# Causal attention on one Trainium2 chip: two head pairs on separate 64-row groups, two key tiles per exponential, masks off TensorE

## What was changed

The four heads of a group become two pairs. A pair lies on 64 rows of the array, each pair with its own 64 rows and with its own PSUM bank for the result. The maxima pass takes 64 queries of one pair and 512 keys per matmul, in a ring of three single banks; before it took 32 queries of four heads and up to 1024 keys in a ring of two double banks. A score slot holds two key tiles and takes four matmuls and one exponential. The causal mask of the maxima is added on VectorE within the maximum (tensor_tensor_reduce); that of the scores is a pair of GpSimd selections after the exponential (cut). The token order is shifted so that the same edge holds on each core. The negated maxima are added into QB on all 128 rows. The key copies into KP are twice as many, of half the size, and wait for a memset of all rows of KP. GpSimd's queue now follows the planner as well: splits of w12 and h1 stand between the cuts, and the splits of h2 come after the layer norm's roots.

```diff
-MB = 2
+MB = 4
 MQ = MB * STEP
 HMT = P // MQ
 MKEYS = MQ * CORES
-PIECE = 1024
+PAIR_COLS = PAIR * STEP
+KPS = 2
...
-PRING = 8
-SRING = 3
+PRING = 5
+SRING = 2
+MRING = 3
...
+    return [("max", u, t, c, p) for t in range(HMT * j, HMT * (j + 1)) for c in range(t + 1) for p in range(PAIRS_G)]
...
+    def fill(until):
+        nonlocal halves
+        cost = 1.49 if halves % 2 == 0 else 1.28
+        while halves < W12_HALVES + H1_HALVES and max(t["pool"], halves_from) + cost <= until:
+            t["pool"] = max(t["pool"], halves_from) + cost
+            pool.append(("half", halves))
+            halves += 1
+            cost = 1.49 if halves % 2 == 0 else 1.28
+
+    def moments(end):
+        nonlocal rstds
+        fill(end)
+        t["pool"] = max(t["pool"], end + hop) + 0.6
+        pool.append(("rstd", rstds))
+        rstds += 1
+        return t["pool"] + hop
...
+    pool += [("rstd", rstds), ("rstd", rstds + 1)] + [("half", n) for n in range(halves, HALVES)] + [("rstd", rstds + 2)]
...
-                    _, _, t, k0, keys = e
+                    _, _, t, c, p = e
                     g = ORDER[u][0]
-                    if g == 0:
-                        pe.wait_ge(kp0_ones, 1)
-                    else:
-                        pe.wait_ge(kp_ones, g)
-                    for i in range((k0 + keys + KEYS_LOAD[g] - 1) // KEYS_LOAD[g]):
-                        pe.wait_ge(kp_loaded[g][i], 16 * 3)
-                    for at in range(0, keys, CH):
-                        width = min(CH, keys - at)
-                        diagonal = k0 + at + width == MKEYS * (t + 1)
-                        queries = QB[:, g, t * MB:(t + 1) * MB, :, :].rearrange("p b h i -> p (b h i)")
-                        last = nc.tensor.matmul(tile[:, at:at + width], queries, KP[:, g, k0 + at:k0 + at + width],
-                                                start=True, stop=not diagonal)
-                        if diagonal:
-                            last = nc.tensor.matmul(tile[:, at + width - MKEYS:at + width], identb, maskb[:, 0:MKEYS],
-                                                    start=False, stop=True)
+                    pe.wait_ge(kp_loaded[g][c * CH // KEYS_LOAD[g]], 16 * 6)
+                    rows = slice(HALF * p, HALF * (p + 1))
+                    queries = QB[rows, g, t * MB:(t + 1) * MB, :, :].rearrange("p b h i -> p (b h i)")
+                    last = nc.tensor.matmul(tile, queries, KP[rows, g, c * CH:(c + 1) * CH], start=True, stop=True)
                 elif kind == "neg":
 
-                    if ORDER[u][1]:
-                        pe.wait_ge(m_ready, sum(j for _, j in ORDER[:u + 1]))
-                    else:
-                        pe.wait_ge(ring_used, RING_INDEX[pieces(u)[-1]] + 1)
+                    pe.wait_ge(m_ready, u + 1)
                     for t in range(HMT):
-                        last = nc.tensor.matmul(tile[0:NEG_ROW + 1, t * P:(t + 1) * P], mx[:, u % 2, t, :], identr[:, :],
-                                                start=True, stop=True)
+                        for p in range(PAIRS_G):
+                            last = nc.tensor.matmul(tile[:, t * P:(t + 1) * P], mx[:, t, P * p:P * (p + 1)],
+                                                    identr[:, :], start=(p == 0), stop=(p == PAIRS_G - 1))
...
-                b, blocks = first_block(j, kt), blocks_of(j, kt)
-                diagonal = b == kt
-                out = PS[:, SBANK + s % SRING, 0:blocks * HG * STEP]
-                last = nc.tensor.matmul(out, KP[:, g, kt * P:(kt + 1) * P],
-                                        QB[:, g, b:b + blocks, :, :].rearrange("p b h i -> p (b h i)"),
-                                        start=True, stop=not diagonal)
-                if diagonal:
-                    last = nc.tensor.matmul(out[:, 0:HG * STEP], identb, maskb[:, MKEYS:MKEYS + HG * STEP],
-                                            start=False, stop=True)
+                b, blocks = first_block(j, kp), blocks_of(j, kp)
+                for i in range(KPS):
+                    kt = KPS * kp + i
+                    for p in range(PAIRS_G):
+                        rows = slice(HALF * p, HALF * (p + 1))
+                        at = i * HBLOCKS * PAIR_COLS
+                        last = nc.tensor.matmul(PS[:, SBANK + PAIRS_G * (s % SRING) + p, at:at + blocks * PAIR_COLS],
+                                                KP[rows, g, kt * P:(kt + 1) * P],
+                                                QB[rows, g, b:b + blocks, :, :].rearrange("p b h i -> p (b h i)"),
+                                                start=True, stop=True)
                 last.then_inc(st_ready, 1)
 
             def weighted(s):
-                u, g, j, kt = STEPS[s]
+                u, g, j, kp = SLOTS[s]
                 pe.wait_ge(exp_done, s + 1)
+                if s in CUT_INDEX:
+                    pe.wait_ge(cut_done, KPS * (CUT_INDEX[s] + 1))
                 if s == 0:
-                    pe.wait_ge(v_ones, 1)
-                elif kt == 0:
+                    pe.wait_ge(v_ones, 2)
+                elif kp == 0:
                     pe.wait_ge(o_copied, u)
-                q0 = P - STEP * blocks_of(j, kt)
-                for h in range(HG):
-                    last = nc.tensor.matmul(PS[SLOT * h:SLOT * h + VW, OB, q0:P], V[:, kt, g * HG + h, :],
-                                            PR[:, s % PRING, h, q0:P], start=(kt == 0), stop=(kt == key_tiles(j) - 1))
+                for i in range(KPS):
+                    kt, skip = KPS * kp + i, i if on_diagonal(j, kp) else 0
+                    blocks = blocks_of(j, kp)
+                    q0 = P - STEP * (blocks - skip)
+                    for h in range(HG):
+                        at = i * HBLOCKS
+                        weights = PR[:, s % PRING, h // PAIR, at + skip:at + blocks,
+                                     STEP * (h % PAIR):STEP * (h % PAIR + 1)]
+                        last = nc.tensor.matmul(PS[SLOT * h:SLOT * h + VW, OB, q0:P], V[:, kt, g * HG + h, :], weights,
+                                                start=(kt == 0), stop=(kt == HBLOCKS * (j + 1) - 1))
...
-                nc.scalar.activation(PR[:, s % PRING, :, q0:P].rearrange("p h (b i) -> p b h i", i=STEP),
-                                     PS[:, SBANK + s % SRING, 0:blocks * HG * STEP].rearrange(
-                                         "p (b h i) -> p b h i", h=HG, i=STEP), ACT.Exp).then_inc(exp_done, 1)
+                width = PAIR_COLS * blocks_of(j, kp)
+                bank = SBANK + PAIRS_G * (s % SRING)
+                nc.scalar.activation(
+                    PR[:, s % PRING, :, :, :].rearrange("p m (k b) c -> p (m k) (b c)", k=KPS)[:, :, 0:width],
+                    PS[:, bank:bank + PAIRS_G, :].rearrange("p m (k n) -> p (m k) n", k=KPS)[:, :, 0:width],
+                    ACT.Exp).then_inc(exp_done, 1)
 
...
+                for row, part in copies:
+                    for p in range(PAIRS_G):
+                        to, own = HALF * p + row, QUAD * g + ROW16 * p
+                        sp.dma_start(KP[to:to + ROW16, g, cols].bitcast(f32),
+                                     part[own:own + ROW16, cols].bitcast(f32)).then_inc(kp_loaded[g][i], 16)
...
+            def cut(s):
+
+                u, g, j, kp = SLOTS[s]
+                pool.wait_ge(exp_done, s + 1)
+                for i in range(KPS):
+                    edge = PR[:, s % PRING, :, i * (HBLOCKS + 1), :].rearrange("p m (h i) -> p m h i", h=PAIR)
+                    nc.gpsimd.affine_select(out=edge, in_=edge, pattern=[[0, PAIRS_G], [0, PAIR], [CORES, STEP]],
+                                            base=CORES - 1, channel_multiplier=-1, compare_op=ALU.is_ge,
+                                            fill=0.0).then_inc(cut_done, 1)
...
                 tile = ring_tile(n)
+                if kind == "max":
+                    _, u, t, c, p = e
+                    j, at = ORDER[u][1], t % HMT
+                    dve.wait_ge(ring_ready, n + 1)
+                    dst = mpart[:, u, at, p, c:c + 1]
+                    if c == t:
+                        if n:
+                            dve.wait_ge(ring_used, n)
+                        nc.vector.tensor_tensor_reduce(added[:, :], tile, maskb[:, :], 1.0, LOWEST,
+                                                       ALU.add, ALU.max, dst).then_inc(ring_used, 1)
+                    else:
+                        nc.vector.tensor_reduce(dst, tile, AX.X, ALU.max).then_inc(ring_used, 1)
+                    if e == pieces(u)[-1]:
+                        dve.wait_ge(ring_used, n + 1)
+                        to = mx[:, :, :].rearrange("p t (m r) -> p t m r", m=PAIRS_G)[:, :, :, NEG_ROW]
+                        nc.vector.tensor_reduce(to, mpart[:, u, :, :, 0:HMT * (j + 1)], AX.X,
+                                                ALU.max).then_inc(m_ready, 1)
...
                     g, j = ORDER[e[1]]
```

(126 more changed lines are left out.)

196 lines of the change are left out of this document (102 added, 94 removed).

## What the kernel has to compute

```python
# x: (1, 2048, 128), H = 16, D = 8
q, k, v = (layernorm(x) @ W.T + b, split in heads)      # three weights
q, k = rope(q), rope(k)
scores = einsum('bhqd,bhkd->bhqk', q, k) / sqrt(D)
scores = scores + triu(-inf, k=1)                       # causal
out = einsum('bhqk,bhkd->bhqd', softmax(scores), v)
x = x + layernorm(out @ Wo.T + bo)
n = layernorm(x)
h = silu(tlin(n, w1)) * tlin(n, w2)                     # tlin(x, w) = (x @ w.T) * s, hidden width 512
h = gelu(tlin(h, h1)); h = gelu(tlin(h, h2))
x = x + layernorm(tlin(h, w3))
```

## Where the time went without the edit

| what | value |
|---|---|
| median of 3 runs | 146.4 us (143.84 to 147.59) |
| span of the profiled execution, slowest core | 145.2 us |
| spans of the 8 cores in it | 139.5 to 145.2 us |
| PE busy / PE weight loads busy | 121.2 us (83%) / 85.6 us (59%) |
| DVE / ACT / POOL busy | 88.4 us (61%) / 71.7 us (49%) / 50.0 us (34%) |
| exponentials on ACT | 96, 40.5 us |
| row maxima on DVE | 32 groups of 31.5 us and 16 of 13.0 us |

### Its profile

One profiled execution on the slowest core, in us unless ns is written; L12 is line 12 of the kernel. 1 busy time (PEld: TensorE's weight loads), 2 busy tenths in 40 slices (PEclk: granted clock), 3 DMA queues, 4 the chain that ended last, 5 costly groups with the idle time before them and its releaser, 6 DMA issues.

```text
span 145.2 us, 3395 instructions; the slowest of 8 cores (139.5 to 145.2 us)
## 1 busy us (share of the span) xinstructions
PE 121.2 (83%) x1333; PEld 85.6 (59%) x1333; DVE 88.4 (61%) x191; ACT 71.7 (49%) x167; POOL 50.0 (34%) x48
## 2 busy tenths in 40 slices
PE   6518279687888799999999999999999875999950
PEld 2113045356746455676687676777777642999940
DVE  4480495589688876875777677675535335533123
ACT  3223071957842146628627837853746640668210
POOL 8741053204920007999999930000003002000010
PEclk9995955999999968999999999999999999999998
DMA  4889994022499889800000000000000000000001
GB/s 114 153 101 238 229 228 112 0 54 55 96 213 207 190 217 348 274 5 0 5 0 5 0 2 5 0 5 0 7 0 5 0 5 2 0 0 0 0 5 36
DMA packets 7714, 10.58 MB, mean 73 GB/s; under 512 B 849, under 2 KB 4434, under 8 KB 7698
## 3 DMA queue, kind: packets, MB, share of 16 engines
q1 hardware_dynamic: 7698, 10.36, 29.6%
HBM read 7.07 MB, written 0.13 MB: 50 GB/s over the span
## 4 chain that ended last, share of the span: by engine, by line
PE 55%; issue 16%; DVE 12%; DMA 8%; ACT 3%; SPq 3%; POOL 1%; POOLq 1%; DVEq 0%; ACTq 0%
PE PS L565 15%; PE PS L518 13%; PE PS L582 11%; DMA X<-in_x 8%; DVE mpart L965 4%; PE PS L457 4%; PE PS L530 3%; PE PS L521 2%; PE PS L569 2%; ACT XN L668 1%; PE PS L431 1%; DVE mx L965 1%; DVE QB L973 1%; PE PS L535 1%; SPq L347 1%
## 5 line engine op out<-in xcount | busy, mean ns | idle before, releaser
L722 ACT ACTIVATE PR<-PS 128x512 f32<-128x512 f32 (+3 forms) x96 | 40.5, 477 | 33.5 <-PE PS L569 25.6
L965 DVE TENSOR_REDUCE mpart<-PS 128x1 f32<-128x1024 f32 (+3 forms) x32 | 31.5, 1020 | 8.2 <-PE PS L518 7.9
L565 PE MATMUL PS<-QB,KP 128*128 128x512 f32 (+3 forms) x96 | 32.8, 405 | 0.0
L518 PE MATMUL PS<-KP,QB 128*128 128x512 f32 (+1 forms) x80 | 27.0, 418 | 2.1 <-DVE mpart L965 0.8
L819 POOL TENSOR_TENSOR rstd<-var,nhalf 128x1 f32<-128x1 f32 (+1 forms) x5 | 2.9, 587 | 53.9 <-DVE var L924 53.9
L582 PE MATMUL PS<-PR,V 128*9 128x128 f32 (+7 forms) x768 | 20.9, 242 | 0.3 <-ACT PR L722 0.3
L565 PEld LDWEIGHTS PS<-QB,KP 128*128 128x128 f32 x96 | 18.4, 202 | 1.3
L518 PEld LDWEIGHTS PS<-KP,QB 128*128 128x128 f32 x80 | 13.7, 195 | 6.7 <-issue 1.4
L582 PEld LDWEIGHTS PS<-PR,V 128*9 128x9 f32 x768 | 14.7, 90 | 4.2 <-ACT PR L722 2.1
L965 DVE TENSOR_REDUCE mx<-PS 128x1 fp32r<-128x256 f32 (+3 forms) x16 | 13.0, 822 | 4.4 <-PE PS L521 4.2
L569 PE MATMUL PS<-maskb 128*128 128x64 bf16 x64 | 12.8, 203 | 0.0
(11 more groups left out here) (110 smaller groups left out, 178.5 us busy)
## 6 DMA issues: line engine op xcount, KB each, us to landing
h<-in_h SPq DMA_DIRECT2D x2, 1024.0 KB, 9.2
KP<-Khigh SPq DMA_DIRECT2D x12, 128.0 KB, 2.4
X<-in_x SPq DMA_DIRECT2D x4, 256.0 KB, 7.8
cos<-in_cos SPq DMA_DIRECT2D x4, 256.0 KB, 9.5
sin<-in_sin SPq DMA_DIRECT2D x4, 256.0 KB, 9.5
KP<-Klow SPq DMA_DIRECT2D x6, 128.0 KB, 2.4
KP<-Khigh SPq DMA_DIRECT2D x8, 64.0 KB, 2.0
w<-in_w SPq DMA_DIRECT2D x1, 512.0 KB, 5.8
```

The source lines that it names most:

```text
L518: last = nc.tensor.matmul(tile[:, at:at + width], queries, KP[:, g, k0 + at:k0 + at + width], start=True, stop=not diagonal)
L565: last = nc.tensor.matmul(out, KP[:, g, kt * P:(kt + 1) * P], QB[:, g, b:b + blocks, :, :].rearrange("p b h i -> p (b h i)"), start=True, ...
L722: nc.scalar.activation(PR[:, s % PRING, :, q0:P].rearrange("p h (b i) -> p b h i", i=STEP), PS[:, SBANK + s % SRING, 0:blocks * HG * STEP] ...
L965: nc.vector.tensor_reduce(dst, tile[:, 0:keys], AX.X, ALU.max).then_inc(ring_used, 1)
```

## Forecast, written ahead of the run

TensorE was taken to bound attention, with VectorE the next limit: at most 9 us to win, less 4 for order, 2 for cuts behind a split and 1 for h2's splits, leaving 2 us; 144.5 us, between 138.5 and 150.5.

## Timing with the edit

Change in run time: +14.6%.

The change made the kernel slower: 165.59 us median (165.14 to 166.2, 4 runs) beside 147.0 us for the kernel before (143.84 to 155.86, 4 runs), a ratio of 1.146 with a 95% interval of 1.128 to 1.163. All 8 cores are longer, 157.3 to 163.4 us in the profiled execution; their granted TensorE clock is 0.81 to 0.84, where it was 0.94 to 0.97.

The account below looks back on a forecast made before the run.

Parts of the forecast that it names:

- a cut behind a split whose weights land late: GpSimd's queue in attention: cuts stand behind a split whose weights land at 55.24 us; 2 us taken off the gain.
- the strongest way to the other side: GpSimd's queue holds a cut for the whole wait on weights, TensorE's queue stands behind it; kernel takes 150 us.
- The expected gain of TensorE: Attention: side by side, scores save half of 21.8 us, maxima half of 18.9, masks' 5.8 go; some 26 us.
- the 8 us that were given back: TensorE in attention: about 8 us of its saving lost to twice as many weight loads and more tiling changes.
- 10.5 us more for 80 banks: VectorE's maxima in attention: 80 banks of 512 at 0.688 us, 55.0 us where two groups had 31.5 and 13.0.
- The 3.4 us for the negated rows: VectorE in attention: the negated row falls from 5.6 us to an estimated 3.4 us, at 256 columns.
- 9 us of VectorE's idle time: Attention's 60 us of maxima: VectorE had 17 us idle and gains some 8 us of work; at most 9 won.
- 4 us for an imperfect order: Attention: 4 us taken off the 9 us gain for imperfect order on two nearly full engines.
- The splits of h2 at the end: After the last root at 121.9 us: splits take 4 x 2.8 us, to 133.0 us; 1 us taken off.

## Afterwards

### Why the prediction was wrong

The forecast was 144.5 us, a small gain, in a range of 138.5 to 150.5 us; measured were 165.6 us.

**The main cause.** TensorE stood still for 15.2 us in one piece, because the product with V waited for a GpSimd selection (a cut, the causal mask after the exponential) that stood behind splits of the feed-forward weights, and these waited for weights that came 15 us later than before. With these splits alone moved to a later place in GpSimd's queue the kernel took 150.5 us rather than 165.6 us, and with the selections left out 150.6 us. The weights were late because the change issues 60 key copies ahead of them on SyncE rather than 30, at 0.59 us each whatever their size: with 42 copies of the same bytes the first split began 9.3 us earlier and the kernel took 156.2 us, 9.4 us less. The kernel before with 60 copies took 146.7 us, no more than without. It takes two parts of the change to make the stall: the longer issue queue on SyncE, and the cuts that put GpSimd's queue on the path of attention.

**The step that failed.** The prediction named the mechanism, a cut behind a split whose weights land late, and gave it 2 us. It cost 15.1 us, measured by moving the splits away. What went wrong in the size is the arrival of the weights. It was taken from the trace of the kernel before (55.24 us), while the diff doubled what stands ahead of them in SyncE's queue; 30 more issues at 0.59 us are some 17 us, and the weights landed at 70.4 us. The prediction also spoke of one split, where six stand ahead of the cuts, 8.4 us of work. From 55.24 us on these six would have ended at 63.6 us, 3.0 us after the first of these cuts ran in the kernel with the splits moved (60.6 us); so with the old arrival the term would have been some 3 us, an estimate from these rows, and the late arrival is nearly all of the miss. The same mechanism as the strongest way to the other side was given 150 us. With the arrival put 15 us later that is 165 us, but the other terms of the sum were off too, so that this meets the measured 165.6 us is in part luck.

**The expected gain of TensorE.** The prediction halved the time of the scores and of the maxima pass, as products on separate 64-row groups run side by side. They do: two of 512 columns ran in the 0.50 us of one. But of the 80 products of the maxima pass 32 started with no other beside them. No run prices the 8 us that were given back for weight loads and changes of tiling.

The prediction had VectorE as the next limit, with 10.5 us more for 80 banks at 0.688 us, 55.0 us in all; they took 30.5 and 22.1 us, and 32 reads of the accumulator 0.08 us each, 55.2 us, so that term was right. The 3.4 us for the negated rows were exact. Wrong was the gain that was left, 9 us of VectorE's idle time less 4 us for an imperfect order. With the selections left out, the five units from the third to the eighth writing of negated maxima took 40.6 to 40.9 us on the 8 cores, and 42.1 to 42.2 us in the kernel before: 1.2 to 1.6 us were won. From 62 to 106 us TensorE was busy for 39.5 of 44 us and VectorE for 36.1 us, so neither was full. Leaving out half of each reduction, with the splits moved, brought the same five units from 40.6 us to 35.2 to 35.8 us on seven of the 8 cores and ended attention 8 us earlier, which shows that VectorE's reductions held them.

**Costs that were not foreseen.** The first unit of attention (from the first to the second writing of negated maxima) took 12.9 to 13.4 us on each core of the changed kernel, and 10.6 us on each core of the kernel before. TensorE was granted 0.50 to 0.61 of its clock from 43 to 50 us, and 0.76 to 1.00 before. Ahead of this it had waited 1.9 us in one piece for VectorE's maxima, where in the kernel before no wait for maxima was over 0.8 us. The loss of 2.3 to 2.8 us is there also with the splits moved and with the selections left out, so it is part of what these runs are longer than the kernel before, and more than the five later units had won. What the clock is worth there shows in the run with halved reductions: on the one core that kept 0.79 from 42 to 50 us the first unit took 8.6 us, and 10.5 to 11.5 us on the seven with 0.50 to 0.57. All eight had waited the same 1.4 us for the maxima, so the wait alone does not settle the clock, and why it fell stays open.

The clock fell again at the end. In the run without selections TensorE was busy for 18.1 of 21 us on the slowest core, and its clock then fell to half (1.2 GHz of 2.4 GHz) for most of the stretch from 106 to 124 us; in the kernel before, busy for 21.0 of 21 us, the full clock was kept. Of the 2.7 us by which the span of this core exceeds that of the slowest core before (147.9 and 145.2 us), 0.6 us are there when the last root ends (122.48 and 121.87 us); 1.4 us come between it and the first feed-forward product (125.38 and 123.40 us), where the fillers took 5.11 us rather than 2.97 us; and 0.7 us come after. Gaps alone do not explain the clock: two other cores of that run, busy for 18.1 and 18.3 of the same 21 us, kept 0.91 and 0.93 of it. No run held the clock and kept the gaps, so what brings it down is not shown.

The Trainium skill, in "TensorE: Matmul & The Clock Gate", "HAM oscillation — how this bites in real kernels", tells of kernels whose clock is throttled again by gaps in TensorE's work. By that rule a stall is paid for twice, and the trace of the changed kernel agrees for its stall: the granted clock was 0.57 from 64 to 79 us and still 0.50 from 79 to 88 us, with TensorE busy again for 8.6 of 9 us.

**The splits of h2 at the end.** The 8 splits of the second hidden layer's weights, which start after the last root, were given 1 us. In the changed kernel the second hidden layer waited 0.66 us for the last of them; with the selections left out, moving these splits to the front gave 149.9 us rather than 150.6 us, within the spread. The term is small; its size is not settled.

### What to carry to other kernels

When a change puts an engine's queue on the critical path, walk that queue and ask of every instruction ahead of the new work what it waits for, and when that arrives in the kernel after, not in the trace of before. Count DMA issues, not only bytes, ahead of any load that something waits for: here each cost the issuing queue 0.59 us. And halving the busiest engine's work pays only down to the next engine's, and the work that the change adds there counts against it: VectorE was busy for 9.04 us of 12.50 in the middle of attention before, got 9.1 us more to do over the span, and halving TensorE's products won 1.2 to 1.6 us in five units.

### What was not expected of the hardware

- A key copy took 0.58 us of SyncE's queue with 32 rows and 0.59 us with 16 rows, and 0.59 us also when its rows were twice as long. The Trainium skill's "DMA: Bandwidth & Descriptors", "Rules for kernel authors", advises to join small transfers into large ones; here the trace bears that out by the issuing queue, not by bandwidth.
- The masked maximum, an add and a maximum over 512 columns of PSUM in one instruction, took 0.692 us beside 0.684 us for the plain maximum, with 0.08 us more to read the accumulator. The mask on VectorE costs some 0.09 us of each maximum.
- The filler products that are meant to keep TensorE's clock up took 5.11 us at half clock in place of 2.97 us on the slowest core without selections, and stood ahead of the turn that the feed-forward network waits for. On the 8 cores of that run they took 2.97 to 5.89 us.
- The first unit of attention ran at a granted clock of 0.50 to 0.61 on all 8 cores of the changed kernel, after TensorE had waited 1.9 us in one piece, and took 12.9 to 13.4 us in place of 10.6 us.
